# Quarter tiles for a score projection, folded column components, and a new bank plan in a window attention kernel

## The diff under test

The score projection's weight G was a 128 x 128 matrix with a 64 x 64 block for each image and zeros beside them; one product per group of eight windows. Now G stands as 64 x 64 in both halves, and four products of 64 x 64, two row tiles by two column tiles, do two groups of windows. Each row tile writes a bank of its own, so the groups come out crosswise and are moved to g by four ScalarE instructions of 64 partitions where there was one of 128 for each group.

The components used cosines and sines of 256 columns as two accumulated products of 128 columns. Since columns w and w + 128 have the same cosine or sine up to the sign of the mode's parity, GpSimd now adds and subtracts the halves of x1t and act_h first (x1f, act_f), even modes take the sum and odd modes the difference, and a component is one product per parity, 32 columns wide.

The banks are laid out anew. On TensorE the value projection of the next strip's first half stands at the end of a strip, the convolution is in one piece, and the feed-forward products stand before and after it. Both gelus stand together on ScalarE. SyncE issues the stores of the components, four for a strip where ScalarE issued two, and the loads follow the same strip loop as the engines.

```diff
-    colb = np.pad(colb, [(0, 0), (0, 0), (0, 64 - COMP)])
+    colb = np.stack([colb[:, 0, 0::2], colb[:, 0, 1::2]], 1)
+    colb = np.pad(colb, [(0, 0), (0, 0), (0, 32 - M)])
...
-        g_w = keep_sb("g_w", [128, 128])
+        g_w = keep_sb("g_w", [128, C])
...
-        B_G = (0, 1, 6, 7)
-        B_V = ((4, 5), (4, 5))
-        B_S = ((0, 1), (6, 7))
-        B_Z = (2, 3)
-        B_C = (0, 1)
+        B_G = ((6, 7), (4, 5))
+        B_V = ((0, 1), (0, 1))
+        B_S = ((6, 7), (4, 5))
+        B_Z = (3, 2)
+        B_C = (6, 7)
         B_F = ((2, 3), (4, 5))
-        B_P = ((6, 7), (0, 1))
-        B_A = ((2, 3), (4, 5))
-        B_T = ((6, 7), (2, 3))
+        B_P = ((0, 1), (6, 7))
+        B_A = ((0, 1), (2, 3))
+        B_T = ((0, 1), (2, 3))
+        B_GATE = (0, 1)
...
+            def store(c2):
+                n = c2 - 1 if isinstance(c2, int) else sp.snap(c2 - 1)
+                for r in range(2):
+                    sp.wait_ge(z_ok[r], c2)
+                for part in range(2):
+                    for odd in range(2):
+                        q = 64 * part + 32 * odd
+                        sp.dma_start(zv[n, part, odd:COMP:2], zs[q:q + M].rearrange(
+                            "k g (r c) -> k (g r) c", r=4)).then_inc(z_out, 16)
...
+            def folded(dst, src, done):
+                for k, op in ((0, ALU.add), (1, ALU.subtract)):
+                    pool.tensor_tensor(dst[:, k], src[:, 0], src[:, 1], op).then_inc(done[k], 1)
+
+            def folded_x1(par, c1, c2):
+                pool.wait_ge(t_ok[1][1], c1)
+                if c2 is not None:
+                    pool.wait_ge(z_ps[1], c2)
+                folded(x1f, x1t[par], x1f_ok)
+
+            def folded_hidden(c1):
+                pool.wait_ge(f_ok[0], c1)
+                pool.wait_ge(f_ok[1], c1)
+                folded(act_f, act_h, actf_ok)
...
                     for j in range(CH):
                         windows(1 - par, j)
+                if since >= 1:
+                    folded_x1(1 - par, c1, c2 if since >= 2 else None)
+                    folded_hidden(c1)
...
             def scores_in(j, n1):
                 sc.wait_ge(g_ps[j], n1)
-                sc.activation(g[:, 8 * j:8 * j + 8].rearrange("c k w -> c (k w)"), bank[B_G[j]][:],
-                              ACT.Identity, bias=g_b[:]).then_inc(g_ok[j], 1)
+                for a in range(2):
+                    for b in range(2):
+                        k = 2 * j + (a ^ b)
+                        last = sc.activation(g[a * C:a * C + C, 8 * k:8 * k + 8].rearrange("c k w -> c (k w)"),
+                                             bank[B_G[j][a]][b * C:b * C + C, :], ACT.Identity,
+                                             bias=g_b[b * C:b * C + C])
+                last.then_inc(g_ok[j], 1)
...
             def strip(n1, par, s, following, since=2, until=2):
                 c2, c1, c0, cn = counts(sc, n1)
-                if since >= 2:
-                    gelu(1, c2)
-                scores_in(2, c0)
-                scores_in(3, c0)
+                scores_in(1, c0)
                 values(0, c0)
                 if since >= 2:
                     columns(0, c2)
+                    columns(1, c2)
                 exponentials(0, c0)
-                if since >= 2:
-                    columns(1, c2)
                 values(1, c0)
-                if since >= 2:
-                    store(c2)
                 exponentials(1, c0)
...
                 transposed(1, c0)
                 if since >= 1:
                     gelu(0, c1)
+                    gelu(1, c1)
                 token_major(0, par, c0)
                 if until >= 2:
                     scores_in(0, cn)
                 token_major(1, par, c0)
-                if until >= 2:
-                    scores_in(1, cn)
...
             def scaled(q, c1, c2):
                 if q == 0 and c2 is not None:
-                    v.wait_ge(z_ps[1], c2)
+                    v.wait_ge(actf_ok[1], c2)
...
                 maxima(0, c0)
                 shifted(0, c0)
+                maxima(1, c0)
                 if since >= 1:
                     variance(1, c1)
-                maxima(1, c0)
                 shifted(1, c0)
...
             def project_scores(j, n1):
 
-                p.wait_ge(xw_ok[j], n1)
-                mm(bank[B_G[j]][:], g_w[:], xw[:, 8 * j:8 * j + 8].rearrange("c k w -> c (k w)")).then_inc(g_ps[j], 1)
+                for k in (2 * j, 2 * j + 1):
+                    p.wait_ge(xw_ok[k], n1)
+                p.sem_inc(ready, 1)
+                for b in range(2):
+                    for a in range(2):
+                        k, c, o = 2 * j + (a ^ b), slice(a * C, a * C + C), slice(b * C, b * C + C)
+                        last = mm(bank[B_G[j][a]][o, :], g_w[c, :], xw[c, 8 * k:8 * k + 8].rearrange("c k w -> c (k w)"))
+                last.then_inc(g_ps[j], 1)
...
-            def components(r, par):
-
-                for e in range(2):
-                    for part, src in ((0, x1t[par]), (1, act_h)):
-                        last = mm(bank[B_Z[r]][64 * part:64 * part + 64, :], colb[:, e, :],
-                                  src[:, e, 4 * r:4 * r + 4, :], e == 0, e == 1)
+            def components(r):
+
+                for part, src in ((0, x1f), (1, act_f)):
+                    for odd in range(2):
+                        q = 64 * part + 32 * odd
+                        last = mm(bank[B_Z[r]][q:q + 32, :], colb[:, odd, :], src[:, odd, 4 * r:4 * r + 4, :])
                 last.then_inc(z_ps[r], 1)
...
             def strip(n1, par, s, following, since=2, until=2):
                 c2, c1, c0, cn = counts(p, n1)
-                if since >= 1:
-                    p.wait_ge(x1_ok[1], c1)
-                project_values(0, c0)
-                if since >= 1:
-                    p.wait_ge(t_ok[0][0], c1)
-                project_scores(2, c0)
-                if since >= 1:
-                    p.wait_ge(t_ok[0][1], c1)
-                project_scores(3, c0)
                 scores(0, c0)
                 if since >= 1:
-                    for a in range(2):
-                        p.wait_ge(t_ok[1][a], c1)
+                    for k in range(2):
+                        p.wait_ge(t_ok[1][k], c1)
                 if since >= 2:
-                    for q in range(2):
-                        p.wait_ge(f_ok[q], c2)
-                    components(0, par)
-                    components(1, par)
+                    for k in range(2):
+                        p.wait_ge(x1f_ok[k], c2)
+                        p.wait_ge(actf_ok[k], c2)
+                    components(0)
+                    components(1)
                 scores(1, c0)
                 p.wait_ge(v_ok[0], c0)
                 project_values(1, c0)
-                for a in range(2):
-                    p.wait_ge(s_sub[0][a], c0)
-                p.wait_ge(x_in[par], loaded(p, c0, par))
-                p.sem_inc(ready, 1)
-                convolve(taps_order[0:2], par)
                 if since >= 2:
                     for r in range(2):
                         p.wait_ge(z_ok[r], c2)
                 if since >= 1:
                     feed_forward(0)
-                convolve(taps_order[2:3], par)
+                for a in range(2):
+                    p.wait_ge(s_sub[0][a], c0)
+                p.wait_ge(x_in[par], loaded(p, c0, par))
+                p.sem_inc(ready, 1)
+                convolve(taps_order, par).then_inc(c_ps, 1)
                 p.wait_ge(v_ok[1], c0)
+                transpose_probs(0, c0)
+                for a in range(2):
+                    p.wait_ge(s_sub[1][a], c0)
                 if since >= 1:
                     feed_forward(1)
-                convolve(taps_order[3:9], par).then_inc(c_ps, 1)
-                for a in range(2):
-                    p.wait_ge(s_sub[1][a], c0)
-                transpose_probs(0, c0)
                 p.wait_ge(h_ok, c0)
                 transpose_probs(1, c0)
+                p.wait_ge(p_ok[0], c0)
+                convolved(0)
                 if since >= 1:
                     p.wait_ge(h2_ok[0], c1)
-                    p.wait_ge(h2_ok[1], c1)
-                convolved(0)
                 convolved(1)
                 attended(0, c0)
                 attended(1, c0)
                 if until >= 2:
                     project_scores(0, cn)
                 token_major(0, c0)
                 if until >= 2:
+                    if since >= 1:
+                        p.wait_ge(h2_ok[1], c1)
                     project_scores(1, cn)
                 token_major(1, c0)
+                if until >= 2 and s < STRIPS - 1:
+                    for k in range(2):
+                        p.wait_ge(t_ok[0][k], c0)
+                    project_values(0, cn)
```

More of the change, by code:

```diff
@@ L263, in link @@
                 v.wait_ge(dve, steps[0])
-            for tile in (fc2_w, same_w, g_w):
+            for tile in (fc2_w, same_w):
```

(104 more changed lines are left out.)

15 lines of the change are left out of this document (6 added, 9 removed).

## The computation

```python
qw, kw, vw = (to_windows(q), to_windows(k), to_windows(v))
attn = softmax(einsum('ntc,nsc->nts', qw, kw) * SCALE)
ow = einsum('nts,nsc->ntc', attn, vw)
attn_out = conv1x1(from_windows(ow, B, H, W), out_w, out_b) * gate[:, :, None, None]
ms = conv1x1(relu(conv3x3(x, ms1_w) + ms1_b), ms2_w, ms2_b)
x1 = x + attn_out + ms
h = gelu(layernorm(x1) @ fc1_w.T + fc1_b)
out = x1 + h @ fc2_w.T + fc2_b
```

```python
x_ht = dht_2d(x)
out_ht[:, :, :20, :20] = compl_mul2d(x_ht[:, :, :20, :20], w1)
y = gaussian_smoothing_4d(dht_2d(out_ht) / (H * W)) * mask
```

## The kernel as it stood

| what | value |
|---|---|
| median of 3 runs | 4742.0 us (4738.92 to 4752.71) |
| the profiled execution's own time | 4748.18 us |
| its span | 4746.0 us |
| TensorE busy (PE) | 4317.1 us, 91% of the span |
| TensorE weight loads (PEld) | 2591.8 us, 55% |
| VectorE busy (DVE) | 3095.2 us, 65% |
| ScalarE busy (ACT) | 2727.0 us, 57% |
| GpSimd busy (POOL) | 1582.1 us, 33% |
| granted TensorE clock, mean | 0.97 |

### Its profile

How to read it: one execution, slowest core, us unless ns; L and a number is a source line. 1 busy time by engine, 2 the same in 40 slices (tenths; PEclk the granted TensorE clock), 3 DMA queues, 4 the chain that set the end, 5 groups by cost and what they waited for, 6 DMA issues and landing times. The chain is left out here.

```text
span 4746.0 us, 223157 instructions
## 1 busy us (share of the span) xinstructions
PE 4317.1 (91%) x98530; PEld 2591.8 (55%) x98530; DVE 3095.2 (65%) x12792; ACT 2727.0 (57%) x4570; POOL 1582.1 (33%) x1335
## 2 busy tenths in 40 slices
PE   0899999999999999989999999999999999366998
PEld 0455555555555555555555555555555555136766
DVE  0577777776777777767777777677777777136333
ACT  4566666666666666666666666665556555002444
POOL 2334334443443433434343344333344343000000
PEclk9999999999999999999999999999999999666999
DMA  9222222222222222222222222211111111863999
GB/s 287 97 94 93 85 87 91 94 94 94 93 92 94 93 88 84 92 92 92 94 94 92 84 86 93 85 59 56 59 59 59 55 58 41 236 245 121 340 340 336
DMA packets 286082, 549.25 MB, mean 116 GB/s; under 512 B 14864, under 2 KB 229296, under 8 KB 270448
## 3 DMA queue, kind: packets, MB, share of 16 engines
q1 hardware_dynamic: 198608, 480.00, 28.8%
q10 hardware_dynamic: 84768, 55.06, 4.7%
q0 software_dynamic: 1792, 0.52, 0.2%
HBM read 358.30 MB, written 176.16 MB: 113 GB/s over the span
## 5 line engine op out<-in xcount | busy, mean ns | idle before, releaser
L493 POOL TENSOR_TENSOR rstd<-vare,minus_half 128x16 f32<-128x16 f32 x256 | 742.5, 2901 | 2039.5 <-DVE vare L692 2039.5
L767 PE MATMUL bank<-xt,conv_w 64*32 64x512 f32 (+1 forms) x18432 | 1114.0, 594 | 2.6 <-issue 1.4
L701 DVE SCALAR_TENSOR_TENSOR act_h<-bank,rstd,ffn_b 128x64 f32<-128x64 f32 x4096 | 796.9, 274 | 6.1 <-PE bank L767 5.6
L710 DVE SCALAR_TENSOR_TENSOR x<-bank,x_b,xt 128x512 f32<-128x512 f32 x512 | 350.8, 744 | 665.6 <-PE bank L767 665.5
L560 ACT ACTIVATE hid<-bank,conv_b 128x512 f32<-128x512 f32 x256 | 162.1, 684 | 921.2 <-PE bank L767 921.2
L497 POOL TENSOR_TENSOR prob<-prob,rden 128x512 f32<-128x512 f32 x512 | 518.4, 1045 | 323.9 <-DVE rden L672 323.9
L679 DVE BATCH_NORM_STATS2 stats<-x1t 128x6 f32<-128x64 f32 x4096 | 542.9, 210 | 108.1 <-ACT x1t L573 104.5
L767 PEld LDWEIGHTS bank<-xt,conv_w 64*32 64x32 f32 x18432 | 384.6, 105 | 410.7 <-issue 374.7
L767 PE MATMUL bank<-xw,g_w 128*128 128x512 f32 x1024 | 536.8, 627 | 17.3 <-POOL xw L501 15.9
L656 DVE TENSOR_REDUCE mx<-bank 128x8 f32<-128x512 f32 x512 | 329.6, 686 | 255.7 <-PE bank L767 255.7
L767 PE MATMUL bank<-x1t,colb 128*64 128x512 f32 x1024 | 470.3, 602 | 8.6 <-ACT act_h L578 6.7
(11 more groups left out here) (142 smaller groups left out, 6185.3 us busy)
## 6 DMA issues: line engine op xcount, KB each, us to landing
xt<-in_x SPq DMA_DIRECT2D x240, 640.0 KB, 5.0
out<-stage SPq DMA_DIRECT2D x256, 512.0 KB, 8.0
xg<-in_x SPq DMA_DIRECT2D x96, 1024.0 KB, 8.3
mode_columns<-zs ACTq DMA_DIRECT2D x256, 160.0 KB
work<-mode_columns SPq DMA_DIRECT2D x40, 1024.0 KB, 10.7
xs<-in_x SPq DMA_DIRECT2D x8, 4096.0 KB, 20.2
w<-in_w ACTq DMA_DIRECT2D x2, 6400.0 KB, 54.8
xt<-in_x SPq DMA_DIRECT2D x8, 1152.0 KB, 5.4
```

The costliest lines, as they stand in the source:

```text
L493: pool.tensor_tensor(rstd[:, q], vare[:, q], minus_half[:], ALU.pow).then_inc(rstd_ok[q], 1)
L701: last = v.scalar_tensor_tensor(out=act_h[:, q, h, a * C:a * C + C], in0=bank[B_F[q][a]][:, h * C:h * C + C], scalar=rstd[:, q, h, a:a + 1 ...
L710: last = v.scalar_tensor_tensor(out=x1[:, :, at], in0=bank[B_A[q][k]][:].rearrange("c (h w) -> c h w", h=WS), scalar=x1_b[:], in1=xt[par][ ...
L767: return p.matmul(o, l, r, start=start, stop=stop, skip_group_check=True)
```

## On the chip

The edit hardly moved the run time (+0.5%).

The changed kernel took 4767.26 us (median of 12 runs, 4755.52 to 4786.0); the kernel before, beside it, 4747.72 us (12 runs, 4738.92 to 4755.83). The ratio is 1.005, with a 95% interval of 1.0041 to 1.0058: slower by half a per cent, where 4470 us had been forecast. The profiled execution's span is 4773.5 us.

A forecast was written before the change was run, and what follows sets the result against it. TensorE was taken to bound the strip loop: 3.9 us removed a strip, less 1.5 to 2 us of new waiting, left 2.1 us net, times 128 strips 270 us, hence 4470 us, range 4320 to 4650.

The forecast's parts named there:

- The removed work, 3.9 us a strip: On TensorE, score projection from about 4.1 to 2 us and components from 3.7 to about 1.8, together 3.9 a strip.
- The bound becomes about 25.7: TensorE's 30.6 us a strip, taken as the strip loop's bound, falls to about 25.7 us.
- What was added on other engines: Per strip, four more projection evictions on ScalarE, 2.8 us less two stores' issue, and four GpSimd sums, 8.3 us.
- the sum: Prediction's account per strip: 3.9 us removed, 1.5 to 2 us new waiting, 2.1 us net; 2.8 us added evictions.
- 1.5 to 2 us of new waiting at the strip's turn: At the strip's turn ScalarE runs some 10 us of evictions in a row beside about 8 us of TensorE products.
- The strongest way to the other side: GpSimd folds slow VectorE's softmax and moments; with evictions, strips stretch 0.9 us over before, 4860 us; chance of slower 0.14.

The follow-up runs named there:

- loads later: Changed kernel, but SyncE issues the components' stores first, then the next strip's rows, then, after the strip's sum, the gate's piece: 4653.77 us.

## Looking back

### Why the prediction was wrong

The main cause: TensorE ran out of instructions. The change drew the groups of short products together, with the loads beside them, and in that dense stretch TensorE used up its instructions faster than they were brought to it. It had no more of them in all (71453 matmul records in 3000 us, 71444 before); what changed is how close the short ones stand. Idle time that no other engine ended rose from 40.1 us to 239.3 us in 3000 us, that is from 0.4 to 2.5 us a strip; stops ended 1.23 to 1.57 us after a 16 KB transfer of the instruction queue had landed. Two edits that leave every product as it is show the price: with the loads and stores held until the dense stretch of short products is over, the changed kernel took 4599.26 us instead of 4767.26; with one feed-forward product moved back among the convolution's taps it took 4670.01 us, and that product's stops went from 73.9 us to 0.0 in 3000 us.

The strip's account, from the steady 3000 us (at four softmax multiplications a strip: 98 strips before, 97 after, then 101, 102.5 and 100):

| us a strip | before | after | loads later | loads and stores after the dense stretch | one product among the taps |
|---|---|---|---|---|---|
| TensorE busy | 29.7 | 27.0 | 26.4 | 26.1 | 27.0 |
| stops for instructions ("issue") | 0.4 | 2.5 | 1.6 | 1.5 | 1.6 |
| waits for the evictions to g | 0 | 1.2 | 1.5 | 1.5 | 1.3 |
| granted clock | 0.99 | 0.96 | 0.99 | 0.99 | 0.97 |
| median time, us | 4747.72 | 4767.26 | 4653.77 | 4599.26 | 4670.01 |

Point by point:

- **The removed work, 3.9 us a strip.** The score projection fell from 4.1 to 2.1 us, as forecast: four quarter tiles do run at once. The components fell from 3.7 to 2.5 us instead of 1.8, because after a stop TensorE ran them at the lower clock (granted 0.50 in the window behind one stop); with that cured they took 196.7 / 102.5 = 1.9 us. The scores, run behind the same stops, grew from 2.4 to 2.8 us. Of 3.9 us, 2.6 came off the busy time.
- **"The bound becomes about 25.7."** This is the step that failed. It took TensorE's 97% busy time for a bound by products alone and put stops for instructions at nothing; they came to 2.5 us a strip. What makes them is the order, with the place of the loads: one feed-forward product moved back among the convolution's taps took them from 2.5 to 1.6 us a strip with every product left as it is. Long products help where they stand between the short ones: with the unfolded components put back there, the stops fell to 1.8 us and about 256 us of products made the changed kernel only 31 us slower. The long score projections, which the changed order has elsewhere, did not help the supply: with them put back the stops rose to 3.3 us, and the kernel was only 59 us slower while the 1.2 us of waits for evictions went.
- **What was added on other engines** came about as forecast: ScalarE's busy time rose by 2.9 us a strip (2.8 in the sum), the four sums on GpSimd took 9.4 us (8.3), and in the steady stretch TensorE waited for neither the sums nor any other work of GpSimd.
- **1.5 to 2 us of new waiting at the strip's turn.** The mechanism was right and the size a little high: the wait for the evictions to g is 1.2 us a strip. It was the only waiting in the sum; the 2.1 us more of stops were missing from it. 2.6 us less busy time, 2.1 us more stops and 1.2 us of waits, less 0.4 us of an old wait that went, leave the strip 0.3 us longer, about 40 us over 128 strips; 20 us were measured.
- **The strongest way to the other side**, that folds on GpSimd slow VectorE and with the evictions stretch the strip by 0.9 us over before, came nearer in sign, but named another cause than the one that the runs show. VectorE's difference of means did grow from 181 to 830 ns beside the folds, and went back to 181 ns without them, but without the folds, and with the longer components that this brings back, the kernel was 31 us slower, not faster; what the hold costs by itself stays open. The Trainium skill ("SBUF — State Buffer", section "SBUF: two separate sides") says that a VectorE operation with two SBUF inputs and a GpSimd operation that reads SBUF hold a port pair one against the other for a whole instruction; the 830 ns beside sums of about 2360 ns agree.

Left open: whether the spread products and the late loads together reach the forecast 4470 us, which wasn't tried, how the 1.2 to 1.6 us between landing and going on come about, and how often a transfer can start at most.

### What to carry to other kernels

Before an order is changed on an engine that looks full, look where its short products will stand together: 64 records of them run in 1.1 us here, a transfer brings about 126 and hardly ever came sooner than 3.3 us after the one before, and five such groups with only the components between them outran it. Read "issue" in the list of waits by place: a stop in the middle of a group, moving by a fixed number of records from strip to strip, is the instruction supply. Set long products between the short ones, and the large loads beside long products; both leave every engine's work as it is and were worth 97 and up to 168 us here. The right place is that of the kernel at hand: moving the loads to the same place in the kernel before cost 177 us.

### What the runs showed of the hardware

- TensorE's instructions come in transfers of 16.4 KB on a queue of their own, one for each 126 matmul records, 3.3 us or more apart in 99 of 100 cases. Beside loads at a DMA share of 1.00 two of them started only at 562.08 and 719.01 us, after TensorE had stopped at 561.73 and 718.52 us; but stops of 1.7 us also occurred at a DMA share of 0.00.
- After a stop of 2.56 us TensorE's granted clock was 0.50 for the next products, and a pair of component records took 1.07 us instead of 0.60. With loads and stores kept out of the dense stretch 24 of 1632 component records ran at the lower clock, 490 of 1556 in the changed kernel.
- The place of the same loads moved the kernel before by 3.8% up, the changed one by 2.4% down (4653.77 / 4767.26 = 0.976).
- Eight score evictions of 64 partitions took 682 ns each, nearly as long as those of 128 (697 ns): half the partitions saved 15 ns.
